# One block without the barrier ahead of the mix, and attention's first preparation and first row maxima spread between batches 4 to 15 of the mix

## The diff under test

The gated attention becomes a set of programs in the block of the other layers; its tiles lie in the space of attention's stacks and preparation. VectorE and GpSimd prepare the first batches of the mix within the last two steps of the gated attention. The mix runs steps -1 to 3 alone, then five steps with pieces of attention's `step(-2)` and seven with pieces of `step(-1)` between them. The mix's banks change: keys in 1, gate in 6, output in 0, and the transposes in 2 until step(-1) starts, which needs banks 2 to 5; from then on they share bank 0 with the output, come last in the step and wait for y. The counter of the norm statistics becomes one for all layers.

```diff
-def gated_attention(core):
+def gated_attention(core, ctx, space, more):
...
+    def vector(dve, between=None):
...
             if live(p):
                 dve.wait_ge(ln_y.rstd_done, p + 1)
                 upto(dve, x_ok, p)
                 normalize(nc, ln_y, lambda t: z[:, t, :], lambda t: y[:, t, :]).then_inc(z_ok, 1)
+            if s == B - 1:
+                between()
...
-        L.free_semaphores()
...
+    def banks_free(pe):
+        pe.wait_ge(value_pre_ok, B)
+        pe.wait_ge(gate_ok, B)
+        pe.wait_ge(qk_act_ok, B)
+        pe.wait_ge(gated_ok, 2 * B)
...
-SHARED_FROM = B - 7
+MIX_ALONE = 3
+MIX_WITH = ((-2, 0, (0, 3, 6, 10, 14, 20)), (-1, 1, (0, 3, 6, 9, 12, 15, 17, 20)))
+AT_SHARED = MIX_ALONE + len(MIX_WITH[0][2]) + 2
...
-    BK_AT, BK_K, BK_R, BK_OUT = 0, 1, 2, 3
+    BK_K, BK_R, BK_OUT = 1, 6, 0
+    def bank_at(h):
+        return 2 if h < AT_SHARED else BK_OUT
...
             if live(m):
+                dve.wait_ge(x_before, m + 1)
                 upto(dve, ln_x.shift_done, m)
...
     def tensor(pe):
+        def turn(h):
+            pe.wait_ge(a_ok, h + 1)
+            upto(pe, aT_ok, h)
+            for t in range(T):
+                last = nc.tensor.transpose(ps[:, bank_at(h), t * P:t * P + P], a[:, t, :], core.ident[:, :])
+            last.then_inc(aT_mm, 1)
...
             if live(s):
                 pe.wait_ge(k_act_ok, s + 1)
                 upto(pe, y_ok, s)
+                if live(f) and f >= AT_SHARED:
+                    pe.wait_ge(aT_ok, f + 1)
...
-            if live(h):
-                pe.wait_ge(a_ok, h + 1)
-                upto(pe, aT_ok, h)
-                for t in range(T):
-                    last = nc.tensor.transpose(ps[:, BK_AT, t * P:t * P + P], a[:, t, :], core.ident[:, :])
-                last.then_inc(aT_mm, 1)
+            if live(h) and h < AT_SHARED:
+                turn(h)
             if live(f):
...
                 last.then_inc(r_mm, 1)
+            if live(h) and h >= AT_SHARED:
+                pe.wait_ge(y_ok, s + 1)
+                turn(h)
...
-def finish_mix(mix_step, step):
-    mix_step(SHARED_FROM, 1)
+def finish_mix(mix_step, first, step, free):
+    for s in range(first, MIX_ALONE + 1):
+        mix_step(s, s % 2)
+    free()
     step(FIRST_STEP, 1)
-    cuts = (0, 3, 5, 8, 10, 12, SLOTS)
-    for i, (start, end) in enumerate(zip(cuts, cuts[1:])):
-        mix_step(SHARED_FROM + 1 + i, i % 2)
-        step(FIRST_STEP + 1, 0, range(start, end))
+    at = MIX_ALONE
+    for b, u, cuts in MIX_WITH:
+        for start, end in zip(cuts, cuts[1:]):
+            at += 1
+            mix_step(at, at % 2)
+            step(b, u, range(start, end))
     mix_step(B, 0)
...
-                finish_mix(mix.vector(dve), step)
-                nc.vector.tensor_copy(future_bf[:, :], future[:, :]).then_inc(made, 1)
-                step(-1, 1)
+                mix_step = mix.vector(dve)
+                def fill_mix():
+                    core.wait_weights(dve)
+                    nc.vector.tensor_copy(future_bf[:, :], future[:, :]).then_inc(made, 1)
+                    mix_step(-3, 1)
+                    mix.weights(dve)
+                    mix_step(-2, 0)
+                gau.vector(dve, fill_mix)
+                finish_mix(mix_step, -1, step, lambda: dve.wait_ge(gau_x_ok, B))
...
+                gau.tensor(pe)
                 core.wait_weights(pe)
-                finish_mix(mix.tensor(pe), step)
+                gau_banks_free(pe)
+                mix_step = mix.tensor(pe)
+                mix_step(-2, 0)
+                pe.wait_ge(mix.weights_ok, 1)
...
+                finish_mix(mix_step, -1, step, free_for_attention)
                 for sem in (mix.r_ok, mix.y_ok, mix.relu_ok, mix.aT_ok):
                     pe.wait_ge(sem, B)
-                pe.wait_ge(made, 2)
-                step(FIRST_STEP + 2, 1)
                 pe.wait_ge(ones_in, 32)
```

More of the change, by code:

```diff
@@ L212, in take_stats @@
     for t in tiles:
[L213 removed]
+        core.nc.vector.bn_stats(st.stats[:, t, :], src(t)).then_inc(core.stats_done, 1)
+        core.stats_taken += 1
 def take_moments(core, dve, st, src, b):
@@ L556 @@
-SHARED_FROM = B - 7
+    L = Layer(core, "gau", ctx)
+    w_hidden, w_qk, w_out = space.take([2 * HID]), space.take([D]), space.take([HID // P, D])
+    keep, inv_pos = space.take([N]), space.take([N])
+    b_value, b_out = space.take([HID]), space.take([D])
+    per_feature = more.take([12])[:, 0:9]
+    ln_g, ln_b, b_qk = (per_feature[:, i:i + 1] for i in range(3))
+    b_gate, os_gamma, os_beta = (per_feature[:, i:i + 2] for i in (3, 5, 7))
+    a, a_bias = space.take([2, T, D]), space.take([2, T, D])
@@ new lines, in gated_attention @@
+    n2, nT = space.take([T, D]), space.take([N])
+    value_pre, value = space.take([T, HID]), space.take([2, T, HID])
+    gateT = space.take([2, 2, N])
+    qk_act, q_aff = space.take([N]), space.take([N])
+    qT, kT = space.take([N]), space.take([N])
+    relu, prob = space.take([3, N]), space.take([3, N])
+    gatedT = more.take([2, N])
+    y, z = more.take([T, D]), more.take([T, D])
+    ln_x, ln_a, ln_y = Stats(L, "ln_x"), Stats(L, "ln_a"), Stats(L, "ln_y")
+    weights_in = L.sem("weights_in")
@@ new lines, in gated_attention @@
+    x_in = [L.sem("x_in_even"), L.sem("x_in_odd")]
+    a_ok, n2_ok, a_bias_ok = L.sem("a_ok"), L.sem("n2_ok"), L.sem("a_bias_ok")
+    nT_mm, nT_ok = L.sem("nT_mm"), L.sem("nT_ok")
+    value_mm, value_pre_ok, value_ok = L.sem("value_mm"), L.sem("value_pre_ok"), L.sem("value_ok")
+    gate_mm, gate_ok = L.sem("gate_mm"), L.sem("gate_ok")
+    qk_mm, qk_act_ok, q_aff_ok, q_ok, k_ok = (L.sem("qk_mm"), L.sem("qk_act_ok"), L.sem("q_aff_ok"), L.sem("q_ok"),
+                                              L.sem("k_ok"))
@@ new lines, in gated_attention, with width @@
+    score_mm, relu_ok, prob_ok = L.sem("score_mm"), L.sem("relu_ok"), L.sem("prob_ok")
+    attn_mm, gated_ok = L.sem("attn_mm"), L.sem("gated_ok")
+    out_mm, y_ok, z_ok, x_ok = L.sem("out_mm"), L.sem("y_ok"), L.sem("z_ok"), L.sem("x_ok")
+    BK_NT, BK_VALUE, BK_GATE, BK_SCORE = 0, 1, 3, 5
+    BK_QK, BK_ATTN, BK_OUT = 0, 5, 7
+    SCORES = ((0, 0, 0), (1, 1, 0), (3, 1, 3 * P), (2, 2, 0))
+    def width(kt):
+        return N - kt * P
+    w_loads = [
+        (core.ident[:, :], dram["ident"]),
+        (w_hidden[:, :], dram["W_hidden"]), (w_qk[:, :], dram["W_qk"]),
+        (w_out[:, :, :], dram["W_out"].rearrange("(j p) d -> p j d", p=P)),
+        (keep[:, :], dram["keep"]), (inv_pos[:, :], dram["inv_pos"]),
+        (b_value[:, :], dram["b_hidden"][0:HID].partition_broadcast(P)),
+        (b_out[:, :], dram["b_out"].partition_broadcast(P)),
+        (per_feature[:, :], dram["gau_vectors"]),
+    ]
@@ new lines, in gated_attention, with sync, load_x @@
+    W_IN = 16 * len(w_loads)
+    def sync(sp):
+        def load_x(b, u):
+            sp.dma_start(x[:, b, :, :], dram["x"][b].rearrange("(t p) d -> p t d", p=P)).then_inc(x_in[u], 16)
+        load_x(0, 0)
+        load_x(1, 1)
+        for dst, src in w_loads:
+            sp.dma_start(dst, src).then_inc(weights_in, 16)
+        core.load_weights(sp)
+        with sp.Fori(1, B // 2) as pair:
+            for u in range(2):
+                sp.wait_ge(x_in[u], 16 * pair)
+                load_x(2 * pair + u, u)
@@ new lines, in vector, with step @@
+    def vector(dve, between=None):
+        nc.vector.memset(core.eps[:, :], EPS)
+        nc.vector.memset(core.minus_half[:, :], -0.5)
+        nc.vector.memset(core.minus_one[:, :], -1.0)
+        def step(s, u):
+            h, g, f, p, gu, fu = s + 3, s + 2, s + 1, s - 1, u, 1 - u
+            if live(s):
+                for i, (kt, bank, at) in enumerate(SCORES):
+                    dve.wait_ge(score_mm, 3 * s + bank + 1)
+                    if i == 0:
+                        upto(dve, prob_ok, 3 * s)
+                    w = width(kt)
+                    r = nc.vector.scalar_tensor_tensor(
+                        relu[:, bank, at:at + w], ps[:, BK_SCORE + bank, at:at + w], 0.0, keep[:, 0:w],
+                        ALU.max, ALU.mult)
+                    if kt != 1:
+                        r.then_inc(relu_ok, 1)
+            if live(g):
+                dve.wait_ge(ln_x.rstd_done, g + 1)
+                upto(dve, a_bias_ok, g - 1)
+                normalize(nc, ln_x, lambda t: a[:, gu, t, :], lambda t: x[:, g, t, :]).then_inc(a_ok, 1)
+            if live(p):
+                dve.wait_ge(ln_y.rstd_done, p + 1)
+                upto(dve, x_ok, p)
+                normalize(nc, ln_y, lambda t: z[:, t, :], lambda t: y[:, t, :]).then_inc(z_ok, 1)
+            if s == B - 1:
+                between()
+            if live(f):
+                dve.wait_ge(value_mm, f + 1)
+                upto(dve, value_ok, f)
+                for j in range(2):
+                    last = nc.vector.tensor_tensor(
+                        value_pre[:, 2 * j:2 * j + 2, :],
```

(186 more changed lines are left out.)

281 lines of the change are left out of this document (15 added, 266 removed).

## The computation

```python
x = x + _layernorm(_L0_attn_ref(_layernorm(x), ...))   # gated attention: relu(sim)^2, causal, times a gate
x = x + _layernorm(_L0_ffn_ref(_layernorm(x), ...))    # channel mix, below
x = x + _layernorm(_L1_attn_ref(_layernorm(x), ...))   # causal softmax attention, 16 heads of 8, rotary
x = x + _layernorm(_L1_ffn_ref(_layernorm(x), ...))    # soft mixture of experts

# channel mix
x_prev = concatenate([zeros, x[:, :-1, :]], axis=1)
xr = mu_r * x + (1.0 - mu_r) * x_prev
xk = mu_k * x + (1.0 - mu_k) * x_prev
r = sigmoid(einsum('btc,dc->btd', xr, W_r))
k = einsum('btc,dc->btd', xk, W_k)
out = r * einsum('btc,dc->btd', square(relu(k)), W_v)

# causal attention, its core
scores = einsum('bhtd,bhsd->bhts', rope(q), rope(k)) * scale
attn = softmax(where(causal, -inf, scores))
```

## The kernel as it stood

| | |
|---|---|
| time, median of 3 runs | 1423.28 us (1419.84 to 1429.29) |
| the profiled execution: time, span | 1428.25 us, 1426.5 us |
| TensorE busy (weight loads apart) | 1292.7 us, 91% of the span |
| VectorE busy | 1117.0 us, 78% |
| ScalarE busy | 833.4 us, 58% |
| GpSimd busy | 642.5 us, 45% |
| mean granted TensorE clock | 0.955 |

### Profiler output for the unedited kernel

How to read it: one execution, slowest core, us unless ns; L and a number is a source line. 1 busy time by engine, 2 the same in 40 slices (tenths; PEclk the granted TensorE clock), 3 DMA queues, 4 the chain that set the end, 5 groups by cost and what they waited for, 6 DMA issues and landing times.

```text
span 1426.5 us, 30114 instructions
## 1 busy us (share of the span) xinstructions
PE 1292.7 (91%) x10596; PEld 784.7 (55%) x10596; DVE 1117.0 (78%) x3149; ACT 833.4 (58%) x1540; POOL 642.5 (45%) x954
## 2 busy tenths in 40 slices
PE   4999899598479999999999999997899999999997
PEld 2666566376334454454555545442566766667665
DVE  5899997476588999999999999873677777777763
ACT  3444344375327888888888888774344444444443
POOL 2454544275625666666666666543222322223211
PEclk9999999799859999999999999997799999999999
DMA  6000000000333333333333333300000000000000
GB/s 192 22 1 1 1 1 1 3 1 9 88 112 102 105 110 106 106 105 106 111 108 106 106 106 106 99 2 1 0 9 9 15 9 11 13 9 16 9 15 15
DMA packets 61303, 73.03 MB, mean 51 GB/s; under 512 B 5540, under 2 KB 50020, under 8 KB 61156
## 3 DMA queue, kind: packets, MB, share of 16 engines
q1 hardware_dynamic: 61156, 71.13, 17.3%
HBM read 32.77 MB, written 29.36 MB: 44 GB/s over the span
## 4 chain that ended last, share of the span: by engine, by line
PE 58%; DVE 6%; issue 5%; POOL 4%; DMA 4%; ACT 3%; SPq 1%; POOLq 0%; ACTq 0%; DVEq 0%
PE ps L1247 9%; PE ps L1193 6%; PE ps L1731 4%; PE ps L1779 4%; PE ps L1769 4%; PE ps L1757 4%; PE ps L1667 4%; PE ps L1207 3%; PE ps L1680 3%; DMA att_prep<-att_prep 2%; PE ps L1320 2%; PE ps L1278 2%; ACT att_e L1107 2%; PE ps L1660 2%; PE ps L694 2%
## 5 line engine op out<-in xcount | busy, mean ns | idle before, releaser
L1107 ACT ACTIVATE att_e<-ps 128x512 f32<-128x512 f32 x640 | 349.2, 602 | 61.9 <-PE ps L1193 57.9
L1066 POOL TENSOR_SCALAR_AFFINE_SELECT att_e<-att_e 128x512 f32<-128x512 f32 (+1 forms) x320 | 174.9, 548 | 214.6 <-ACT att_e L1107 205.0
L1207 PE MATMUL ps<-att_stacks 48*128 48x384 bf16 (+3 forms) x1024 | 212.7, 312 | 21.7 <-DMA att_stacks<-att_laid_out 13.4
L1193 PE MATMUL ps<-att_stacks 50*128 50x384 bf16 (+3 forms) x1024 | 215.0, 305 | 15.9 <-ACT att_e L1107 11.3
L1247 PE MATMUL ps<-att_e,att_v 128*32 128x256 f32 (+2 forms) x2560 | 208.2, 398 | 7.4 <-POOL att_e L1066 5.8
L935 DVE TENSOR_REDUCE att_top<-ps 128x2 f32<-128x1024 f32 x128 | 155.4, 1216 | 28.9 <-PE ps L1227 28.7
L1193 PEld LDWEIGHTS ps<-att_stacks 50*128 50x128 bf16 x1024 | 69.9, 94 | 166.6 <-issue 73.9
L937 DVE TENSOR_REDUCE att_top<-ps 128x2 f32<-128x768 f32 x128 | 121.7, 951 | 9.4 <-PE ps L1227 7.5
L1441 DVE TENSOR_REDUCE moe_top<-ps 128x1 f32<-128x512 f32 x128 | 84.7, 683 | 13.6 <-PE ps L1660 13.4
L1227 PEld LDWEIGHTS ps<-att_future_bf 64*128 64x128 bf16 x1280 | 75.1, 98 | 25.3 <-issue 4.2
L1207 PEld LDWEIGHTS ps<-att_stacks 48*128 48x128 bf16 x1024 | 69.2, 95 | 28.6 <-issue 16.9
(11 more groups left out here) (197 smaller groups left out, 2935.3 us busy)
## 6 DMA issues: line engine op xcount, KB each, us to landing
att_stacks<-att_laid_out SPq DMA_DIRECT2D x128, 192.0 KB
att_laid_out<-att_prep SPq DMA_DIRECT2D x32, 384.0 KB, 3.0
att_prep<-att_prep SPq DMA_DIRECT2D x64, 128.0 KB, 2.4
att_laid_out<-att_prep SPq DMA_DIRECT2D x32, 256.0 KB, 2.9
x<-in_x SPq DMA_DIRECT2D x16, 256.0 KB, 3.1
att_laid_out<-att_prep SPq DMA_DIRECT2D x32, 128.0 KB, 2.7
out<-x SPq DMA_DIRECT2D x16, 256.0 KB, 2.3
att_stacks<-att_top_row SPq DMA_DIRECT2D x64, 8.0 KB
```

The lines of the kernel that those rows point to most:

```text
L1066: nc.gpsimd.affine_select(blocks, blocks, pattern, ALU.is_ge, 0.0, 0, -1).then_inc(causal_ok, 1)
L1107: nc.scalar.activation(e[:, j, i * N:i * N + N], ps[:, BK_SCORE + i, :], ACT.Exp, scale=DH ** -0.5).then_inc(exp_ok, 1)
L1193: last = nc.tensor.matmul(ps[:, BK_SCORE + i, c:c + N - tile * P], k_stack[rows, u, pair, tile * P:tile * P + P], q_stack[rows, u, pair, t ...
L1207: nc.tensor.matmul(top_bank(n, i)[:, c:c + (qt + 1) * P], q_stack[rows, u, head // 2, qt * P:qt * P + P], k_stack[rows, u, head // 2, 0:(q ...
```

## A guess before measuring

Order and latency, no engine, bound the kernel around the change. From 259 us the terms reach 286, 323, 393 and 398 at attention's first scores, 24 us less than before; forecast 1399 us, range 1385 to 1417.

## Measured

Run time went down by 1.2%.

The changed kernel takes 1408.45 us (median of 4 runs, 1406.52 to 1409.95) against 1425.26 us before (4 runs of the same comparison): ratio 0.9878, 95% interval 0.9852 to 0.9904, so 1.2% faster. The profiled executions span 1406.9 us and 1426.5 us; the one of the kernel before took 1428.25 us, 3.0 above its median, so differences between the two traces come out 2.8 us larger than the 16.8 us between the medians. TensorE's busy time is almost as before, 1286.4 us of 1292.7, and VectorE's 1114.4 of 1117.0: nothing was saved in work. The mean granted clock is 0.969 instead of 0.955.

The account below looks back on a forecast made before the run.

Parts of the forecast that it names:

- The start of the mix: At the seam after gated attention: without the barrier, the first key product comes at about 259 us, clock up, 15 us gained.
- Five batches alone, 5.37 us each: Mix batches before any attention preparation: five at 5.37 us, 27 us in all, ending at 286 us.
- Five batches with preparation, 7.5 us each: Mix batches with attention's preparation between them: estimated from 63 us for six before, less tail and DMA; ending at 323 us.
- Seven batches with three units of maxima, 10 us each, and a tail of 5: Last mix batches: three 1.216 us maxima on 5.37, with rotations and a wait about 10 each, to 393; tail to 398.
- The sum: Path up to attention's first scores: the terms end at 398 us against 422.64 before, 24 us less.
- The strongest way to the other side: In-order queues lock mix and maxima: a mixed batch costs 15 us, not 10; scores at 428, about 1429 us; no own chance.

## Review

### Why the prediction was right in direction and too large in size

The main cause of the gain is the mix's early start, which the barrier had ruled out, not the row maxima that no longer stand alone. Before, TensorE was idle 12.67 us between the last gated batch and the mix's first transposes; in the changed kernel they follow without a wait. TensorE's timeline, the first line before, the second in the changed kernel:

```profile
272.69 1.09 PE L688 MATMUL ps<-ident,att_e 128*128 128x128 f32 x4 [12.67 <-ACT att_e L258]
259.79 0.60 PE L676 MATMUL ps<-ident,att_e 128*128 128x128 f32 x4
```

In the 12.67 us the last batch's gating, output and norm ran out on the other engines, all engines met, and only then was the mix's first norm made. The meeting itself took about 1.1 of them, from the end of GpSimd's last addition in the gated attention (266.15) to VectorE's first operation behind the barrier (267.29):

```profile
264.89 1.26 POOL L440 TENSOR_TENSOR x<-x,gau_z 128x512 f32<-128x512 f32 x1 [1.33 <-DVE gau_z L266]
267.29 0.48 DVE L1022 MEMSET att_ones<- 2x512 bf16 x1 [2.58 <-PEq L168]
```

The rest is the end of one chain of work and the start of the next, one after the other. The barrier's removal and the earlier norms of the mix were not tried apart, so no run gives each its share.

Merging the blocks alone, with the mix in its old order, took the kernel from 1425.01 to 1413.56 us (ratio 0.9918, 0.9883 to 0.9953); spreading the maxima alone, with the barrier kept, gave 1421.65 (0.9982, 0.9963 to 1.0); the two together 0.9878. At attention's first scores the parts are 13.6 and 6.2 us, the whole is 19.3; in the medians 11.5, 3.4 and 16.8.

**The start of the mix.** The prediction had the mix's first key product, the matmuls that make its k, at about 259 us and 15 us gained. It came at 261.16, 13.4 us earlier than before. The clock was up as forecast: the second key product follows after 5.69 us, before after 8.18.

**Five batches alone, 5.37 us each.** Nearly so at first: the three intervals from batch 1 to batch 4 are 17.07 us, and with the merged block alone six further ones are 32.2, 5.37 each. But the next one is 8.59, since ScalarE's norm of attention's first batch now stands ahead of batch 5; with the merged block alone the same piece lies ahead of batch 11 and costs the same, 8.60. The five took 31.4 us instead of 27.

**Five batches with preparation, 7.5 us each.** This is the step that failed. The term was estimated from the kernel before, and put batch 10 at 323 us; it came at 341.60. Between batches 5 and 10 an interval is 9.8 us in the mean, the worst 14.0 (317.41 to 331.42).

The estimate was too low for the kernel before already. Its ten batches alone end at 331.07, as the first interval is 8.18 us and not 5.37, so that 59.8 us and not 63 are left up to the row maxima. And of the preparation's 20 slots only ten lie between the key products of its batches 11 and 15, at 8.3 us a batch (339.55 to 372.83); the other ten stand behind batch 15, in what the sum took for tail and DMA. The changed kernel puts all 20 between five batches. At the same price a slot, five batches with 20 slots come to about 10 us each; this is an estimate from these intervals.

GpSimd's timeline of the changed kernel shows where part of that price arises. Attention's preparation splits queries and keys into three parts: ScalarE rounds one off, GpSimd subtracts it and hands the rest back.

```profile
315.06 1.16 POOL L1064 TENSOR_TENSOR att_prep<-att_prep 128x512 f32<-128x512 f32 x1 [2.62 <-ACT att_prep L1139]
316.95 1.15 POOL L1069 TENSOR_TENSOR att_prep<-att_prep 128x512 bf16<-128x512 f32 x1 [0.73 <-ACT att_prep L1139]
319.08 1.26 POOL L1054 TENSOR_TENSOR att_prep<-att_prep 128x512 f32<-128x512 f32 x1 [0.98 <-issue]
320.31 0.20 POOL L236 TENSOR_TENSOR mix_ln_x_shifted<-mix_ln_x_moments,eps 128x4 f32<-128x4 f32 x1
...
329.08 1.16 POOL L1064 TENSOR_TENSOR att_prep<-att_prep 128x512 f32<-128x512 f32 x1 [4.55 <-ACT att_prep L1139]
```

GpSimd works in its order of program. The norm of the mix's next batch (L236) stands behind three operations of attention's preparation: two wait for ScalarE to round what GpSimd made (L1139), and the third for a half of the rotated keys that goes through a DMA. ScalarE is late in its turn, for its program has the rounding behind the mix's sigmoid (L666), and that waits for TensorE's gate products (L702), which TensorE's program has behind the transposes of the batch whose norm GpSimd held up:

```profile
327.90 0.60 ACT L666 ACTIVATE att_e<-ps 128x512 f32<-128x512 f32 x1 [3.02 <-PE ps L702]
328.39 0.61 ACT L1139 CAST att_prep<-att_prep 128x512 bf16<-128x512 f32 x1
```

So each chain holds up the other. TensorE's timeline shows the other end of it, two batches of the mix one after the other:

```profile
311.89 1.95 PE L702 MATMUL ps<-att_e 128*128 128x128 f32 x16
...
323.79 0.70 PE L676 MATMUL ps<-ident,att_e 128*128 128x128 f32 x4 [4.39 <-ACT att_e L258]
324.28 3.58 PE L702 MATMUL ps<-att_e 128*128 128x128 f32 x16
```

TensorE waits 4.39 us for the normed batch, and the 16 gate products behind its transposes then take 3.58 us instead of 1.95; the granted clock is 0.77 in the mean from 320 to 335. So the wait costs more than its own length.

What these waits cost was tested. With GpSimd and ScalarE working on constants instead of each other's results, so that neither waits for the other and the queries and keys of attention's first batch come out wrong, the stretch from batch 4 to batch 10 fell from 57.7 to 53.5 us; GpSimd then stood 5.95 us ahead of the addition of the rotated keys, whose DMA was issued 2.9 us into that wait. With one batch of the mix put between the rotation and the addition, the stretch was no shorter, 59.5, and GpSimd stood 4.24 us for ScalarE. With both it fell to 49.7, the first scores came at 393.48 instead of 403.32, and the kernel took 1401.21 us (ratio to before 0.9845). So the two waits together are worth 7.9 us of the stretch, and batches 5 to 10 then take 8.2 us each, still more than 7.5. The remaining 17.5 us over six batches alone (32.2) were not taken apart; GpSimd's work in the stretch, 34.8 us, is by itself more than those 32.2.

The DMA of the rotated half is issued at 316.06 us, and the addition starts at 319.08; GpSimd is idle for the last 0.98 us of that. The Trainium skill, in DMA: Bandwidth & Descriptors, section Anatomy of one DMA — SWDGE (gpsimd) path, puts the fixed part of a DMA at about 2.0 us, most of it the confirmation that the last byte has landed; a figure for DMAs that GpSimd issues. SyncE issues these, 128 KB each, and their median from issue to landing is 2.4 us in the profile of the changed kernel: near that figure; the profile lists none that GpSimd issues.

**Seven batches with three units of maxima, 10 us each, and a tail of 5.** From batch 10 to the first scores the sum had 75 us and the trace has 61.7, so this term was 13.3 us too large, about as much as the one before was too small (49.1 us for 37). A batch did cost 9.5 us (five intervals, 341.60 to 389.17), near the 10 forecast. But two of the seven pieces of maxima lie behind the last key product, where the mix has little left to do, and batch 15 to the first scores is 14.2 us. In this stretch VectorE is the busy engine, 49.74 of 61.72 us.

**The sum.** The two errors nearly cancelled, and that is luck: the first scores came at 403.32 instead of 398, 19.3 us earlier than before instead of 24. The medians show 16.8 us, and 1408.45 us lies in the range given. By the prediction's own figures hiding the maxima gained nothing, as seven batches at 4.6 us are the 32 us that they hide; the 9 us that it left for the spread, from the first key product to the first scores, came from the terms for preparation and tail. They were 5.9 (142.2 us for 148.1), and 4.9 with the barrier kept.

**The strongest way to the other side.** It had the in-order queues lock the mix to the maxima. They did lock, but in the preparation, and at 9.8 us a batch instead of the 15 that the rival needed. Its 428 us left out the tail of 5 that the forecast has; with it the rival comes to 433 and about 1434 us.

### What to carry to other kernels

Where one layer ends and another begins, look at how long the main engine stands between its last product of the one and its first of the other (12.67 us here): work that refills the pipeline can be made ahead of the seam. Such a gain can stay to the end: 13.5 us at the first key product were still 13.6 at the first scores. When two pipelines are interleaved, see in the trace what an in-order engine waits for, another engine or a DMA, and which work of the other pipeline stands behind that wait; a piece of the other pipeline put ahead of the wait can cover it. And try such waits in pairs: moving one here gained nothing (59.5 us for 57.7), as it only uncovered the other, and both together gave more than either. When the price of a stretch is taken from the kernel before, count which work really lies in it there.

### What the runs showed of the hardware that was not expected

The seam of the layers cost more than its idle time: after 12.67 us without work TensorE made the mix's first pair of key products in 2.04 us, with a granted clock of 0.58 in the mean from 260 to 280, and the next pair in 1.13. The same is seen after much shorter waits within the spread mix: after 4.39 us idle the 16 gate products took 3.58 us instead of 1.95, and the next key products 2.07 instead of 1.13.
